# Expert stage in tiles of 128 rows instead of 256, with the down products two tiles behind the up products

**Trace summary.** One profiled execution on the slowest core, in us unless ns is written; L12 is line 12 of the kernel. 1 busy time (PEld: TensorE's weight loads), 2 busy tenths in 40 slices (PEclk: granted clock), 3 DMA queues, 4 the chain that ended last, 5 costly groups with the idle time before them and its releaser, 6 DMA issues. The chain is left out here.

```text
span 1539.0 us, 39907 instructions
## 1 busy us (share of the span) xinstructions
PE 1269.1 (82%) x12512; PEld 1016.4 (66%) x12513; DVE 1002.1 (65%) x2793; ACT 685.2 (45%) x1366; POOL 726.8 (47%) x720
## 2 busy tenths in 40 slices
PE   5568887876777778777830999999999999999996
PEld 5446665654555555555620888888888888888885
DVE  4479888887887887888752455455545545555553
ACT  2266665665665565666500333333333333333331
POOL 0144444746665464665545344444444444444443
PEclk9778887888787787878755999999999999999998
DMA  5411221212212112221110122232222222223232
GB/s 170 126 34 56 62 62 43 59 52 63 61 35 61 48 49 60 61 61 34 30 20 15 31 47 44 42 51 41 44 46 46 44 43 50 43 42 49 43 44 31
DMA packets 77961, 78.71 MB, mean 51 GB/s; under 512 B 26838, under 2 KB 69529, under 8 KB 77852
## 3 DMA queue, kind: packets, MB, share of 16 engines
q0 software_dynamic: 26368, 30.62, 13.0%
q1 hardware_dynamic: 49724, 45.00, 10.6%
q10 hardware_dynamic: 1760, 1.64, 0.3%
HBM read 45.85 MB, written 31.30 MB: 50 GB/s over the span
## 5 line engine op out<-in xcount | busy, mean ns | idle before, releaser
L1200 ACT ACTIVATE act_f<-bH,b 128x256 f32<-128x256 f32 x464 | 194.4, 470 | 435.7 <-PE bH L1178 435.7
L1118 POOL DMA_INDIRECT out_rows<-y,to_id x116 | 194.3, 1675 | 339.5 <-DMA out_rows<-y,to_id 172.4
L1178 PE MATMUL bH<-xT,w_ffn_hi 128*128 128x256 bf16 x1856 | 309.8, 274 | 1.7 <-DVE xT L1233 1.7
L1239 DVE CAST act_hi<-act_f 128x512 bf16<-128x512 f32 x232 | 100.8, 434 | 290.9 <-ACT act_f L1200 290.8
L1178 PE MATMUL bH<-xT,w_ffn_lo 128*128 128x256 bf16 x928 | 254.3, 274 | 0.0
L1165 PE MATMUL bY<-w_ffn_hi,act_hi 128*128 x928 | 254.2, 274 | 0.1
L1165 PE MATMUL bY<-w_ffn_lo,act_hi 128*128 x928 | 253.0, 273 | 0.0
L1165 PE MATMUL bY<-w_ffn_hi,act_lo 128*128 x928 | 252.9, 273 | 0.0
L1178 PEld LDWEIGHTS bH<-xT,w_ffn_hi 128*128 x1856 | 182.4, 98 | 24.0 <-issue 2.1
L794 POOL DMA_INDIRECT table_rows<-entry,slot_i x128 | 140.2, 1095 | 57.2 <-issue 38.9
L1240 DVE TENSOR_TENSOR act_lo<-act_f,act_hi 128x512 bf16<-128x512 f32 x232 | 160.6, 692 | 7.9
(11 more groups left out here) (192 smaller groups left out, 2519.3 us busy)
## 6 DMA issues: line engine op xcount, KB each, us to landing
w_stage<-in_w_ffn SPq DMA_DIRECT2D x32, 512.0 KB, 4.1
out_rows<-h SPq DMA_DIRECT2D x32, 204.0 KB
xln_rows<-x SPq DMA_DIRECT2D x32, 204.0 KB
h<-in_txt SPq DMA_DIRECT2D x32, 154.0 KB
pat<-in_patches SPq DMA_DIRECT2D x8, 600.0 KB, 5.0
table_rows<-entry,slot_i POOLq DMA_INDIRECT x128
x<-xln_rows,from_id POOLq DMA_INDIRECT x116, 2.8
out_rows<-y,to_id POOLq DMA_INDIRECT x116
```

What stands on the lines that cost most here:

```text
L1118: nc.gpsimd.indirect_dma_start(dram["out"], bass.IndirectOffsetOnAxis(ap=to_id[:, k % 2, h:h + 1], axis=0), y[:, k % 2, h], None, compute_ ...
L1178: mm = nc.tensor.matmul(bH[b][:, f * TILE:(f + 1) * TILE], lhs, xT[:, at, p, kc, :], start=i == 0, stop=i == len(parts) - 1)
L1200: ins = nc.scalar.activation(act_f[:, 2 * b + f, :], bH[b][:, f * TILE:(f + 1) * TILE], ACT.Gelu, bias=m.b1[:, bass.ds(e * FC + (2 * b + f ...
L1239: st.do(v.tensor_copy(act_hi[:, at, part], act_f[:, part]))
```

**Timings so far.**

| | us |
|---|---|
| time, median of 3 runs (lowest, highest) | 1542.41 (1538.62, 1545.06) |
| span of the profiled execution | 1539.0 |
| TensorE matmul busy | 1269.1 (82%) |
| VectorE busy | 1002.1 (65%) |
| GpSimd busy | 726.8 (47%) |
| ScalarE busy | 685.2 (45%) |
| mean granted TensorE clock over the span | 0.876 |

**Reference program.**

```python
idx1 = argmax(gates); idx2 = argmax(logits without idx1)      # two experts per token
pos1, pos2 = running positions within the expert; keep = pos < C
xe[idx, pos] += xt                                            # (8, C, 256)
h  = gelu(einsum('ecd,edf->ecf', xe, W1) + b1)                # 256 -> 1024, exact gelu
ye = einsum('ecf,efd->ecd', h, W2) + b2                       # 1024 -> 256
out = ye[idx1, pos1] * w1 * keep1 + ye[idx2, pos2] * w2 * keep2
```

**Modification.** A tile has 128 rows, and the fixed number of tiles becomes 2 x 6528 / 128 + 7 = 109. In slot s TensorE now transposes tile s-1, does the down products of tile s-3 and then the up products of tile s-1. The up products write to two sets of two PSUM banks in turn, four blocks of 128 features to a bank, where there was one set of four banks with two blocks each; the transposes also have two banks in turn. An up product moves 128 columns, not 256; a down product still moves 256. The second bias is one matmul over all 128 partitions of a buffer that GpSimd clears first, where it was a matmul over 3 partitions. The loop unrolls four slots, not two. VectorE's order within a slot is kept: numbers of the tile to add, numbers of the tile to gather, the low half of x, split of the gelu output by bank, and after the first bank the weighing.

```diff
-TILE, PARTS = 256, 2
+TILE = 128
 TILES = 2 * TOKENS // TILE + E - 1
...
-    UP, DOWN = 1, 2
+    UP, DOWN = 1, 3
     TOTAL = TILES + DOWN
-    LOOP_FROM, UNROLL = 4, 2
+    LOOP_FROM, UNROLL = 6, 4
+    BANKS = 2
+    PER_BANK = FC // BANKS
...
-        bX = pb("bX")
-        bH = [pb(f"bH{i}") for i in range(FC // 2)]
+        bX = [pb(f"bX{i}") for i in range(2)]
+        bH = [[pb(f"bH{i}{b}") for b in range(BANKS)] for i in range(2)]
         bY = [pb(f"bY{i}") for i in range(2)]
...
+            nc.gpsimd.memset(b2_rows[:], 0.0).then_inc(q["b2_zero"], 1)
...
                     wait_before_dma(pool, (q["b2_in"], 16), (q["ids_ready"], s + 1), *([(q["turned"], s - 1)] if late(s, 2) else []))
-                    for h in range(PARTS):
-                        nc.gpsimd.indirect_dma_start(x[:, k % 2, h], None, dram["xln"], bass.IndirectOffsetOnAxis(ap=from_id[:, k % 2, h:h + 1], axis=0)
-                                                     ).then_inc(gathered[k % 2], 16)
+                    nc.gpsimd.indirect_dma_start(x[:, k % 2], None, dram["xln"], bass.IndirectOffsetOnAxis(ap=from_id[:, k % 2:k % 2 + 1], axis=0)
+                                                 ).then_inc(gathered[k % 2], 16)
                 if ok(DOWN, TILES):
-                    for h in range(PARTS):
-                        add(d, k, h)
+                    at = (k - DOWN) % 2
+                    wait_before_dma(pool, (q["b2_in"], 16), (q["y_ready"], d + 1), *([(q["added"], 16 * d)] if late(d, 1) else []))
+                    nc.gpsimd.indirect_dma_start(dram["out"], bass.IndirectOffsetOnAxis(ap=to_id[:, at:at + 1], axis=0),
+                                                 y[:, at], None, compute_op=ALU.add).then_inc(q["added"], 16)
...
-                        nc.tensor.matmul(out, m.ones[0:BIAS_PARTS, :], b2_rows[0:BIAS_PARTS, bass.ds(e_down, 1), :].rearrange("p o d -> p (o d)"), start=True, stop=False)
+                    nc.tensor.matmul(out, m.ones[:], b2_rows[:, bass.ds(e_down, 1), :].rearrange("p o d -> p (o d)"), start=True, stop=False)
...
                     pe.wait_ge(q["xT_hi"], u + 1)
                     pe.wait_ge(q["xT_lo"], u + 1)
-                    for b in range(FC // 2):
-                        if late(u, 1):
-                            pe.wait_ge(q["gelu_ready"], (FC // 2) * (u - 1) + b + 1)
-                        for f in range(2):
+                    for b in range(BANKS):
+                        if late(u, 2):
+                            pe.wait_ge(q["gelu_ready"], BANKS * (u - 2) + b + 1)
+                        for f in range(PER_BANK):
...
                     dve.wait_ge(q["xT_hi"], u + 1)
-                    v.tensor_tensor(xT[:, at, 1], x_ps, xT[:, at, 0], ALU.subtract).then_inc(q["xT_lo"], 1)
-                    for b in range(FC // 2):
-                        part = slice(2 * b, 2 * b + 2)
-                        dve.wait_ge(q["gelu_ready"], (FC // 2) * u + b + 1)
+                    v.tensor_tensor(xT[:, at, 1], bX[at][:, 0:KC * TILE].rearrange("p (c n) -> p c n", c=KC), xT[:, at, 0], ALU.subtract).then_inc(q["xT_lo"], 1)
+                    for b in range(BANKS):
+                        part = slice(PER_BANK * b, PER_BANK * (b + 1))
+                        dve.wait_ge(q["gelu_ready"], BANKS * u + b + 1)
                         if late(u, 2):
                             dve.wait_ge(q["down_done"], u - 1)
                         st.do(v.tensor_copy(act_hi[:, at, part], act_f[:, part]))
                         v.tensor_tensor(act_lo[:, at, part], act_f[:, part], act_hi[:, at, part], ALU.subtract).then_inc(q["act_ready"], 1)
                         if b == 0 and ok(DOWN, TILES):
-                            weigh(d, k % 2)
+                            weigh(d, (k - DOWN) % 2)
...
-                for h in range(PARTS):
-                    ins = v.tensor_scalar(y[:, at, h], bY[at][:, h * D:(h + 1) * D], weight[:, at, h:h + 1], None, ALU.mult)
-                    if h == 0:
-                        st.mark(ins)
-                ins.then_inc(q["y_ready"], 1)
+                v.tensor_scalar(y[:, at], bY[at][:, 0:D], weight[:, at:at + 1], None, ALU.mult).then_inc(q["y_ready"], 1)
```

More of the change, by code:

```diff
@@ L60 @@
 NEWTON_ROUNDS = 3
-ATTENTION_STEPS, FFN_STEPS = 155, 18
+ATTENTION_STEPS, FFN_STEPS = 155, 24
 NQK, NV2, NV1, NR2, NCOLS = 0, 2 * PAIR * HEADS, 2 * PAIR * HEADS + PAIR, 2 * PAIR * HEADS + 2 * PAIR, 2 * PAIR * HEADS + 3 * PAIR
@@ L322, in _, with plan_tiles @@
             st.settle()
-def plan_tiles(nc, m, st, small, large):
+def plan_tiles(nc, m, st, small, *large):
     v = nc.vector
@@ L339, in plan_tiles @@
     any_, expert, start, left, rows = [room(TILES) for _ in range(5)]
-    own, other = [large[:, i * TILES * E:(i + 1) * TILES * E].rearrange("p (t e) -> p t e", e=E) for i in range(2)]
+    own, other = [room_[:, 0:TILES * E].rearrange("p (t e) -> p t e", e=E) for room_ in large]
     n1, n2 = m.placed[:, 0:E], m.placed[:, E:2 * E]
@@ L368, in plan_tiles @@
     st.do(v.tensor_tensor(left, left, rows, ALU.subtract))
-    for h in range(PARTS):
-        st.do(v.tensor_tensor(m.valid[:, :, h], left, m.pos_p[:, h:h + 1].to_broadcast([P, TILES]), ALU.is_gt))
+    st.do(v.tensor_tensor(m.valid, left, m.pos_p.to_broadcast([P, TILES]), ALU.is_gt))
     st.do(v.tensor_copy(m.tile_info[:, 0, :], expert))
@@ L1049, in _ @@
             st.settle()
-            plan_tiles(nc, m, st, qk[:].rearrange("p b c -> p (b c)"), qk_sq[:].rearrange("p b c -> p (b c)"))
+            plan_tiles(nc, m, st, qk[:].rearrange("p b c -> p (b c)"), qk_sq[:].rearrange("p b c -> p (b c)"), h[:].rearrange("p r b d -> p (r b d)"))
             st.settle()
 def expert_tiles(nc, m, dram):
-    UP, DOWN = 1, 2
+    UP, DOWN = 1, 3
     TOTAL = TILES + DOWN
-    LOOP_FROM, UNROLL = 4, 2
+    LOOP_FROM, UNROLL = 6, 4
+    BANKS = 2
+    PER_BANK = FC // BANKS
     with ExitStack() as ctx:
@@ L1063, in expert_tiles @@
         b2_rows = sb("b2_rows", [P, E, D], BF16)
[L1064 to L1070, removed]
+        tab = sb("tab", [P, 2, 2], F32)
+        away = sb("away", [P, 2], F32)
+        kept = sb("kept", [P, 4, 2], F32)
+        from_id = sb("from_id", [P, 2], U32)
+        to_id = sb("to_id", [P, 2], U32)
+        weight = sb("weight", [P, 2], F32)
+        x = sb("x", [P, 2, D], F32)
         xT = sb("xT", [P, 2, 2, KC, TILE], BF16)
@@ L1074, in expert_tiles @@
         act_lo = sb("act_lo", [P, 2, FC, TILE], BF16)
-        y = sb("y", [P, 2, PARTS, D], F32)
-        bX = pb("bX")
-        bH = [pb(f"bH{i}") for i in range(FC // 2)]
+        y = sb("y", [P, 2, D], F32)
+        bX = [pb(f"bX{i}") for i in range(2)]
+        bH = [[pb(f"bH{i}{b}") for b in range(BANKS)] for i in range(2)]
         bY = [pb(f"bY{i}") for i in range(2)]
-        x_ps = bX[:, :].rearrange("p (c n) -> p c n", c=KC)
-        names = """b2_in ids_ready weight_ready gathered0 gathered1 turned xT_hi xT_lo up_done gelu_ready act_ready
+        names = """b2_in b2_zero ids_ready gathered0 gathered1 turned xT_hi xT_lo up_done gelu_ready act_ready
             down_done y_ready added dve_steps4 tab_in0 tab_in1""".split()
@@ L1099, in _ @@
         def _(sp):
+            sp.wait_ge(q["b2_zero"], 1)
             sp.dma_start(b2_rows[0:BIAS_PARTS].rearrange("p e d -> p (e d)"), dram["bias_parts"][:, D:]).then_inc(q["b2_in"], 16)
@@ L1106, in slot @@
                     start = info(sp, 1, s, E * ROWS - TILE)
-                    sp.dma_start(tab[:, k % 2], dram["table"][bass.ds(start, TILE), :].rearrange("(h p) c -> p h c", p=P)).then_inc(tab_in[k % 2], 16)
+                    sp.dma_start(tab[:, k % 2], dram["table"][bass.ds(start, TILE), :]).then_inc(tab_in[k % 2], 16)
             run(sp, None, slot)
-            sp.wait_ge(q["added"], 16 * PARTS * TILES)
+            sp.wait_ge(q["added"], 16 * TILES)
         @block.gpsimd
         def _(pool):
[L1114 to L1119, removed]
+            nc.gpsimd.memset(b2_rows[:], 0.0).then_inc(q["b2_zero"], 1)
             def slot(s, k, ok):
@@ L1144, in slot @@
                     e_up = info(pe, 0, u, E - 1)
-                    pe.wait_ge(gathered[(k - UP) % 2], uses(u, k - UP, 16 * PARTS))
-                    if late(u, 1):
-                        pe.wait_ge(q["xT_lo"], u)
+                    at = (k - UP) % 2
+                    pe.wait_ge(gathered[at], uses(u, k - UP, 16))
+                    if late(u, 2):
+                        pe.wait_ge(q["xT_lo"], u - 1)
                     for c in range(KC):
-                        for h in range(PARTS):
-                            mm = nc.tensor.transpose(x_ps[:, c, h * P:(h + 1) * P], x[:, (k - UP) % 2, h, c * P:(c + 1) * P], m.ident_f)
+                        mm = nc.tensor.transpose(bX[at][:, c * TILE:(c + 1) * TILE], x[:, at, c * P:(c + 1) * P], m.ident_f)
@@ L1151, in slot @@
                     mm.then_inc(q["turned"], 1)
                 if ok(DOWN, TILES):
-                    at = k % 2
+                    at = (k - DOWN) % 2
```

(58 more changed lines are left out.)

**Outcome.** The edit cost 15.9% of the run time.

| | before | after |
|---|---|---|
| time, median, us (lowest, highest) | 1540.51 (1538.26, 1545.06) | 1783.01 (1782.22, 1783.81) |
| ratio, 95% interval | | 1.1586 (1.1561 to 1.161) |
| span of the profiled execution, us | 1539.0 | 1780.4 |
| one slot of the expert stage, us (mean) | 11.70 (256 rows) | 8.44 (128 rows) |

The kernel became slower by 242.5 us. A slot is measured here, and in all that follows, from the first transpose of one slot to that of the next. The slots account for the loss: 109 x 8.44 = 920 us against 58 x 11.70 = 679 us, plus 241 us.

The account below looks back on a forecast made before the run. The prediction took the loop through gelu and VectorE as the limit: 109 x 6.8 = 741 us against 58 x 11.7 = 679 us, plus 62, and 6 us for the GpSimd queue, giving 1610 us, range 1560 to 1660.

Parts of the forecast that it names:

- the price of TensorE's slot: Expert stage, TensorE: 2.7 us down products, 2.7 up products, 0.6 transposes, bias and gaps; 6.0 us a tile, 654 for 109.
- The loop that the prediction named: Expert stage: up products, gelu, VectorE's work to the low half of x, next up products; 6.8 us a tile.
- GpSimd to add little: Each slot's gather queues after a 1.68 us scatter issue, which waits for the weighing; little or nothing expected, 6 us added.
- 6% less product work: Expert stage: 109 x 128 = 13952 rows instead of 58 x 256 = 14848, so 6% less product work.

**Why the prediction was right in direction and wrong in size.**

The prediction forecast slower, 1610 us with a range up to 1660 us; measured were 1783.01 us.

1. The main cause of the slowdown is TensorE's own instruction stream: the work of naming the expert's weights is paid per tile, not per row, and with twice as many tiles there is no longer time to do it behind the products. A tile needs 48 register operations for weight addresses and two loads of an expert's number, whether it has 128 or 256 rows. With expert 0's weights at fixed addresses for every tile, and every matmul, load and wait kept, the kernel took 1617.42 us instead of 1783.01, a slot 6.81 us instead of 8.44. That is 166 of the 242.5 us, part of it through the granted clock, which was 1.00 in the expert stage there and 0.95 with the addresses worked out.

2. The step that failed was the price of TensorE's slot. The prediction took 6.0 us from 0.114 us an instruction before: 2.7 us for 24 down products, 2.7 us for 48 up products with half the columns, 0.6 us for transposes, one bias and gaps. In the 71 of 94 slots whose down products ran at full clock the slot took 8.26 us: 2.63 us for the down products, 3.71 for the up products, 0.39 for transposes and bias, and 1.53 idle. So the up products and the gaps were mis-sized; the sum had no term for register operations and loads.

   The up products halve only while instructions already stand ahead of the array: groups of three started 0.165 us apart at first and 0.24 us apart once that lead was used up. With the loads put behind the down products there was no lead, and all 48 took 3.81 us from first start to last, 81 ns a product, against 2.62 us with fixed addresses. The difference of 1.19 us over 32 register operations is at least 37 ns for each, the products' reading of the address included. Before, a product moved 256 columns and went out every 0.109 us, longer than the 81 ns that the stream needs, so this was not to be seen; the rate of 0.114 us was the array's and told nothing of the stream's.

   The Trainium skill, page "TensorE: Matmul & The Clock Gate", section "Wait — 56ns, not 53.3ns?", gives 55 to 56 ns from one 128-column product to the next at full clock; the 0.165 us for three agrees. The Trainium skill, same page, section "Architectural detail: the array is 16× 32×32, not 1× 128×128", says that TensorE's queue holds 64 instructions; the trace shows that some products go out at the fast pace before the slow one sets in, but no run here shows the depth. The Trainium skill, same page, section "Back-to-back issue gap", gives about 81 ns a product for a stream of weight loads and 128-column products; here that pace appears with register operations in the stream (81 ns), and with them gone the same pairs ran at 55 to 56 ns, so the measurement decides against the weight load as the reason in this kernel.

3. The loads of the expert's number take part in this. Two of them, each with a check of its range, took 1.42 us of TensorE's stream in both kernels. Before, they began 1.59 us ahead of the last up product and were hidden; after, they began 0.13 us behind it, and TensorE stood idle for 1.51 us a slot. With two more of them a slot grew by 1.78 us and the kernel took 1978.58 us. The first guess, that they only had to be moved out of the way, was wrong: behind the down products, and without their checks, the idle time at the head fell to 0.13 us, yet the kernel still took 1740.26 us, since the up products then had no lead and went out at the slow pace throughout. Idle time labelled "issue" on the busiest engine was here a shortage of instructions, not a delay with a place of its own.

4. The clock added a smaller part. In 23 of 94 slots the down products ran at 1.2 GHz for part of the time and took 3.9 to 4.3 us, not 2.63, in a kernel in which TensorE stood idle at the head of each slot; the granted clock over the stage was 0.95. These slots took 9.01 us and the others 8.26, so the mean of 8.44 us holds about 0.18 us a slot, 20 us in all.

5. The loop that the prediction named, up products, gelu, VectorE, next up products, exists, and its links measured close to the forecast, but it did not set the time. In the kernel after it took 7.26 us in the mean, and the low half of x was ready 1.19 us ahead of the up products that need it. Taking 0.84 us out of that loop gave 1774.57 us, 8 us less and not 92. With fixed addresses, when the stream kept up, the loop did set the slot: the up products began 0.14 us behind the low half, and the slot of 6.81 us is the 6.8 us that the prediction worked out. So the loop was sized rightly and named wrongly as the limit. That the direction came out right is luck in part: it was forecast from a path that did not set the time, and held because TensorE's stream, too, needs longer for two small tiles than the 11.70 us of one large tile before.

6. The prediction judged GpSimd to add little. With fixed addresses TensorE waited 0.7 us a slot for gathered rows (66.6 us in 94 slots), while the loop through VectorE set the slot. With 0.84 us taken out of that loop, and the loads left out as well, the loop was 5.83 us but the kernel took 1609.74 us, only 8 us less. The gather, in GpSimd's order behind the scatter, which waits for the weighing, is thus nearly as long a path. With fixed addresses alone the kernel was still 76 us slower than before the change; 109 x 6.81 - 58 x 11.70 = 64 us of it are the slots.

7. The prediction counted 6% less product work for smaller tiles. It could not show in the time, since TensorE's array was idle 18% of the stage.

**What to carry to other kernels.**

Before tiles are made smaller, count what an engine does once per tile whatever its size: register loads, address arithmetic, waits, small operations on indices. If the profile shows an engine at 99% with long instructions, that says nothing on how fast its instruction stream can go; look in the program for register operations between the products, and price them where the products are short. A quick test is to fix the addresses and see whether the pace changes. A limit that a change does not reach may still be the next one: here it showed as soon as the stream was relieved.

**What the runs showed of the hardware.**

- At 2.4 GHz a product of 128 columns with a weight load of its own went out every 55 to 56 ns; with two register operations to three products it was 81 ns where there was no lead. The profile counts no register instruction as busy, so this appears only as a wider spacing of products of unchanged length, and as "issue".
- A load of one number into a TensorE register took 0.71 us of the stream with the check of its range and 0.36 us without (steps between the trace's records). Two extra ones a slot lengthened the kernel by 195 us, the effect of a lower clock included.
- Idle time at the slot's head went with a lower clock: granted 0.95 with 1.51 us idle in slots of 8.44 us, 0.83 with 2.69 us in slots of 10.22 us, and 1.00 with 0.13 us in slots of 8.01 us. With fixed addresses the clock was 1.00 with 0.70 us idle at the head.
